# A recommendation tower: sixteen tables picked in two float32r parts, dot products ahead of the layers, pairs over DRAM

**Profiler page.** How to read it: one execution, slowest core, us unless ns; L and a number is a source line. 1 busy time by engine, 2 the same in 40 slices (tenths; PEclk the granted TensorE clock), 3 DMA queues, 4 the chain that set the end, 5 groups by cost and what they waited for, 6 DMA issues and landing times.

```text
span 157.9 us, 3004 instructions
## 1 busy us (share of the span) xinstructions
PE 133.4 (84%) x1222; PEld 93.3 (59%) x1222; DVE 87.0 (55%) x218; ACT 51.4 (33%) x124; POOL 80.4 (51%) x88
## 2 busy tenths in 40 slices
PE   0059999999999999999889999799877988427994
PEld 0024455455454545545388998699767976327992
DVE  1399999999889889491029505402732033552010
ACT  3130351352253135203149922001643014662001
POOL 3777777777777878777754763772700000000000
PEclk9999999999999999999999999999999999995699
DMA  3992765765764675999220210220200000000000
GB/s 80 324 362 57 210 162 190 250 182 130 252 198 115 225 250 128 223 405 325 54 65 24 53 51 19 59 60 18 50 21 0 4 0 0 4 0 0 0 0 1
DMA packets 7023, 17.97 MB, mean 114 GB/s; under 512 B 1873, under 2 KB 2513, under 8 KB 6866
## 3 DMA queue, kind: packets, MB, share of 16 engines
q1 hardware_dynamic: 4450, 12.54, 24.3%
q0 software_dynamic: 2560, 5.25, 12.7%
HBM read 17.78 MB, written 0.00 MB: 113 GB/s over the span
## 4 chain that ended last, share of the span: by engine, by line
PE 78%; DVE 9%; ACT 7%; DMA 3%; issue 2%; SPq 1%; DVEq 0%
PE pick_ps L360 41%; PE pick_ps L394 16%; PE dot_ps L382 9%; ACT feat L267 5%; DVE feat L138 4%; PE turn_ps L369 3%; DMA table<-picked 3%; DVE h L208 3%; PE dot_ps L394 2%; PE turn_ps L394 2%; ACT emb L267 1%; PE pick_ps L406 1%; PE pick_ps L433 1%; DVE rest L191 1%; DVE low L194 1%
## 5 line engine op out<-in xcount | busy, mean ns | idle before, releaser
L179 POOL DMA_INDIRECT rows<-tables,row_no x80 | 79.5, 994 | 32.9 <-issue 21.6
L360 PE MATMUL pick_ps<-onehot,table 128*128 128x512 bf16 x98 | 37.8, 386 | 9.5 <-DVE onehot L204 9.5
L360 PE MATMUL pick_ps<-onehot,low 128*128 128x512 bf16 x98 | 37.7, 385 | 0.0
L360 PE MATMUL pick_ps<-onehot,rest 128*128 128x512 bf16 x98 | 37.7, 385 | 0.0
L204 DVE TENSOR_SCALAR onehot<-pick_id,own_row 128x512 bf16<-128x512 f16 x98 | 31.7, 389 | 0.6 <-PE pick_ps L360 0.4
L138 DVE COPY feat<-dot_ps 16x128 f32<-16x128 f32 (+3 forms) x72 | 19.9, 276 | 21.2 <-PE dot_ps L382 20.3
L394 PE MATMUL pick_ps<-feat,w_sb 128*128 128x128 f32 x208 | 26.0, 289 | 4.0 <-ACT feat L267 4.0
L267 ACT ACTIVATE emb<-pick_ps 128x512 f32<-128x512 f32 x12 | 13.0, 1079 | 47.9 <-PE pick_ps L360 47.9
L394 PEld LDWEIGHTS pick_ps<-feat,w_sb 128*128 128x128 f32 x208 | 25.2, 203 | 4.6 <-ACT feat L267 4.3
L360 PEld LDWEIGHTS pick_ps<-onehot,table 128*128 128x128 bf16 x98 | 9.7, 99 | 20.2 <-issue 9.5
L267 ACT ACTIVATE feat<-dot_ps 16x128 f32<-16x128 f32 (+3 forms) x72 | 18.3, 254 | 10.1 <-PE dot_ps L382 9.4
(11 more groups left out here) (32 smaller groups left out, 40.8 us busy)
## 6 DMA issues: line engine op xcount, KB each, us to landing
table<-picked SPq DMA_DIRECT2D x11, 512.0 KB, 3.7
pick_id_sb<-pick_ids SPq DMA_DIRECT2D x12, 256.0 KB, 4.5
w_sb<-w SPq DMA_DIRECT2D x1, 2048.0 KB
rows<-tables,row_no POOLq DMA_INDIRECT x80, 2.9
table<-picked SPq DMA_DIRECT2D x1, 640.0 KB, 5.2
w_sb<-w SPq DMA_DIRECT2D x1, 512.0 KB
feat<-context SPq DMA_DIRECT2D x1, 256.0 KB, 6.9
id_sb<-row_ids SPq DMA_DIRECT2D x1, 80.0 KB, 1.9
```

Of the source, the lines that this page charges most:

```text
L179: pool.indirect_dma_start(rows[:, k % ROWS_HELD, i, :], None, tables, bass.IndirectOffsetOnAxis(ap=row_no[:, c:c + 1], axis=0)).then_inc(r ...
L360: last = pe.matmul(out, part[:, at, D * k:D * (k + 1)], onehot[:, c % HOT, :], start=(k == 0 and m == 0), stop=(k == KR[t] - 1 and m == le ...
```

**Starting point.**

| what | before |
|---|---|
| time, median of 3 runs (lowest to highest) | 161.6 us (160.29 to 162.75) |
| the profiled execution: its own time / its span | 159.73 us / 157.9 us |
| busy in the span: PE, DVE, ACT, POOL | 133.4, 87.0, 51.4, 80.4 us |
| first matmul of the first pick starts | 9.52 us |
| end of the last pick / its copy into `emb` / first dot product | 78.48 / 79.53 / 79.58 us |
| dot products of one group of 64 samples on PE | 2.0 to 2.2 us |
| issue of one gather in an undisturbed stretch, and the gap after it | 0.94 us, 0.30 us |
| transposes of one turn | 0.44 to 0.59 us |
| granted clock of PE over the span | 0.978 |

**Computes.**

```python
e = jnp.stack([tbl_0[ids[:, 0]], ..., tbl_31[ids[:, 31]]], axis=1)   # 512 x 32 x 128
dot = jnp.einsum('bnd,bmd->bnm', e, e)
iu, ju = jnp.triu_indices(32, k=1)
h = jnp.concatenate([dot[:, iu, ju], dense_ctx], axis=1)             # 512 x (496 + 16)
h = jnp.maximum(h @ W_top1 + b_top1, 0.0)                            # 512 wide
h = jnp.maximum(h @ W_top2 + b_top2, 0.0)                            # 256 wide
y = h @ W_top3                                                       # 512 x 1
```

**Patch.** Sixteen tables are picked (138 chunks of 128 rows, where it was 98). ACT rounds each table to float32r (`high`), DVE subtracts that from the table (`low`), and PE does two float32r matmuls to a chunk. The one-hot matrices are float32r too; ACT makes the last one of each table, by an absolute value and a Relu, and DVE the others. The picked ids come as int16, with no conversion. The first table is loaded and split in pieces of two chunks. 64 gathers remain, in 16 turns: 12 of them between picks, 4 between dot groups. All dot groups run after the picks. The dots of a block of 128 samples are copied to `dot_sb`, stored to DRAM as 32 rows of 32, with the 16 context values behind them, and read back as rows of 33, of which 16 columns hold each pair once; so layer 1 contracts over 4 chunks of 128. The three layers run on two halves of 256 samples, after all dots. The diff, cut to its core (lines that were taken out are mostly left away; they are in the kernel above):

```diff
-PICK = 12
+PICK = 16
...
+PIECE = 2
+PIECES0 = KR[0] // PIECE
 TB = 4
+SUB = P // TB
+NB = B // SUB
+TABLES_HELD, IDS_HELD, HOT, ROWS_HELD = 3, 4, 12, 8
+TURN_WITH = [1, 3, 4, 6, 7, 9, 10, 11, 12, 13, 14, 15]
...
+GRP, BLK, HALF = 64, 128, 256
+GROUPS, BLOCKS = B // GRP, B // BLK
...
+PAIR_K = 16
+PC = F * PAIR_K // P
...
+        less_row = sb("less_row", [P, len(STEPS), KRMAX], f32)
+        pick_id = sb("pick_id", [P, IDS_HELD, B], i16)
...
+        high = sb("high", [P, TABLES_HELD, KRMAX * D], f32r)
+        low = sb("low", [P, TABLES_HELD, KRMAX * D], f32r)
+        onehot = sb("onehot", [P, HOT, B], f32r)
+        away = sb("away", [P, B], f32)
+        dot_sb = sb("dot_sb", [P, 2, F, BLK // 4], f32)
+        pairs = sb("pairs", [P, BLOCKS, 4, PC, BLK // 4], f32)
+        w1_sb = sb("w1_sb", [P, PC, H1], f32)
...
+        turn_ps = [pb(f"turn_ps{i}") for i in range(2)]
+        dot_ps = [[pb(f"dot_ps{i}{j}") for j in range(2)] for i in range(2)]
+        pick_ps = [pb(f"pick_ps{i}") for i in range(2)]
+        h1_ps = [[pick_ps[n // 2][:, HALF * (n % 2):HALF * (n % 2 + 1)] for n in range(N1)],
+                 [dot_ps[0][n // 2][:, HALF * (n % 2):HALF * (n % 2 + 1)] for n in range(N1)]]
+        h2_ps = [[turn_ps[n][:, 0:HALF] for n in range(N2)], [dot_ps[1][n][:, 0:HALF] for n in range(N2)]]
+        y_ps = [pick_ps[0][0:1, 0:HALF], pick_ps[1][0:1, 0:HALF]]
+        dot_out = [nc.dram_tensor(f"dot_out{r}", (4, F * (F + 1), BLK // 4), f32).ap() for r in range(BLOCKS)]
...
+        def parts_made(t):
+            return PIECES0 + t
+        def copy_dots(copy, grp, quads):
+            at = GRP // 4 * (grp % 2)
             for s in quads:
+                for j in range(2):
+                    in_ = dot_ps[grp % 2][j][32 * s:32 * s + 32, :].rearrange("p (g f) -> p f g", f=2 * F)
+                    last = copy(dot_sb[32 * s:32 * s + 32, grp // 2 % 2, :, at + 8 * j:at + 8 * (j + 1)],
+                                in_[:, F * (s % 2):F * (s % 2) + F, :])
             return last
...
+            def pick_ids_load(t):
                 if t >= IDS_HELD:
+                    sp.wait_ge(onehot_ready, CHUNK0[t - IDS_HELD + 1] - (t - IDS_HELD + 1))
+                    sp.wait_ge(last_onehot_ready, t - IDS_HELD + 1)
+                sp.dma_start(pick_id[:, t % IDS_HELD, :],
                              pick_ids[t:t + 1, :].broadcast_to([P, B])).then_inc(pick_ids_in[t], 16)
+            def table_load(t):
                 if t >= TABLES_HELD:
+                    sp.wait_ge(low_ready, parts_made(t - TABLES_HELD))
                 sp.dma_start(table[:, t % TABLES_HELD, 0:width(t)],
                              picked[P * CHUNK0[t]:P * CHUNK0[t + 1], :].rearrange("(p k) d -> p (k d)", k=KR[t])
                              ).then_inc(table_in[t], 16)
+            sp.dma_start(id_sb[:, :, :], row_ids).then_inc(row_ids_in, 16)
+            first = picked[0:P * KR[0], :].rearrange("(p k) d -> p (k d)", k=KR[0])
+            n = PIECE * D
+            for j in range(PIECES0):
+                sp.dma_start(table[:, 0, n * j:n * (j + 1)], first[:, n * j:n * (j + 1)]).then_inc(piece_in[j], 16)
+                if j == 0:
+                    pick_ids_load(0)
+            for t in range(1, PICK):
+                pick_ids_load(t)
+                table_load(t)
+                if t == 5:
+                    for r in range(BLOCKS):
+                        sp.dma_start(dot_out[r][:, F * F:F * F + CTX, :], context[r]).then_inc(context_in, 16)
+                    sp.dma_start(small_sb[:, :], small).then_inc(weights_in, 16)
+                elif t in (7, 9):
+                    c = t - 7
+                    sp.dma_start(w1_sb[:, c:c + 2, :], w1[:, c:c + 2, :]).then_inc(weights_in, 16)
+                elif t == 11:
+                    sp.dma_start(w2_sb[:, :, :], w2.rearrange("(c p) n -> p c n", p=P)).then_inc(weights_in, 16)
+            sp.wait_ge(context_in, 16 * BLOCKS)
+            for r in range(BLOCKS):
+                sp.wait_ge(dots_act, 2 * r + 2)
+                sp.wait_ge(dots_dve, 2 * r + 2)
+                sp.dma_start(dot_out[r][:, 0:F * F, :].rearrange("s (a j) g -> s a (j g)", j=F),
+                             dot_sb[:, r % 2, :, :].rearrange("p j g -> p (j g)")).then_inc(dots_stored[r], 16)
+                sp.wait_ge(dots_stored[r], 16)
+                skewed = dot_out[r].rearrange("s (a x) g -> a s x g", x=F + 1)
+                for q in range(4):
+                    sp.dma_start(pairs[32 * q:32 * q + 32, r, :, :, :].rearrange("a s c g -> a s (c g)"),
+                                 skewed[:, :, 1 + PC * q:1 + PC * (q + 1), :].rearrange("a s c g -> a s (c g)")
+                                 ).then_inc(pairs_in[r], 16)
+            sp.wait_ge(y_copied, 2)
...
+            def split_low(t, a, b):
+                at = t % TABLES_HELD
+                dve.tensor_tensor(low[:, at, a:b], table[:, at, a:b], high[:, at, a:b],
                                   ALU.subtract).then_inc(low_ready, 1)
+            def make_onehots(t, k0, k1):
+                i = STEPS.index(KR[t])
+                for k in range(k0, k1):
                     c = CHUNK0[t] + k
                     if c >= HOT:
                         dve.wait_ge(picked_done, c - HOT + 1)
+                    dve.tensor_scalar(onehot[:, c % HOT, :], pick_id[:, t % IDS_HELD, :], own_row[:, i, k:k + 1],
+                                      None, ALU.is_equal).then_inc(onehot_ready, 1)
...
+            for j in range(PIECES0):
+                make_onehots(0, PIECE * j, min(PIECE * (j + 1), KR[0] - 1))
+                dve.wait_ge(high_ready, j + 1)
+                split_low(0, PIECE * D * j, PIECE * D * (j + 1))
+            for t in range(1, PICK):
+                dve.wait_ge(high_ready, parts_made(t))
+                if t >= TABLES_HELD:
+                    dve.wait_ge(picked_done, CHUNK0[t - TABLES_HELD + 1])
+                split_low(t, 0, width(t))
+                dve.wait_ge(pick_ids_in[t], 16)
+                make_onehots(t, 0, KR[t] - 1)
+            for grp in range(GROUPS):
+                dve.wait_ge(dots, grp + 1)
+                if grp >= 4:
+                    dve.wait_ge(dots_stored[grp // 2 - 2], 16)
+                copy_dots(dve.tensor_copy, grp, (2, 3)).then_inc(dots_dve, 1)
...
+            def split_high(t):
+                act.wait_ge(table_in[t], 16)
+                if t >= TABLES_HELD:
+                    act.wait_ge(picked_done, CHUNK0[t - TABLES_HELD + 1])
+                at = t % TABLES_HELD
+                copy(high[:, at, 0:width(t)], table[:, at, 0:width(t)]).then_inc(high_ready, 1)
+            def make_last_onehot(t):
+                i, k, c = STEPS.index(KR[t]), KR[t] - 1, CHUNK0[t + 1] - 1
                 act.wait_ge(pick_ids_in[t], 16)
+                if t == 0:
+                    act.wait_ge(less_row_ready, len(STEPS))
+                else:
+                    act.wait_ge(last_onehot_ready, t)
+                act.activation(away[:, :], pick_id[:, t % IDS_HELD, :], ACT.Abs,
+                               bias=less_row[:, i, k:k + 1]).then_inc(away_ready, 1)
+                act.wait_ge(away_ready, t + 1)
+                if c >= HOT:
+                    act.wait_ge(picked_done, c - HOT + 1)
+                act.activation(onehot[:, c % HOT, :], away[:, :], ACT.Relu, bias=1.0, scale=-1.0
+                               ).then_inc(last_onehot_ready, 1)
...
+            for j in range(PIECES0):
+                act.wait_ge(piece_in[j], 16)
+                n = PIECE * D
+                copy(high[:, 0, n * j:n * (j + 1)], table[:, 0, n * j:n * (j + 1)]).then_inc(high_ready, 1)
+            make_last_onehot(0)
+            split_high(1)
+            make_last_onehot(1)
+            split_high(2)
             for t in range(PICK):
+                if t + 2 < PICK:
+                    make_last_onehot(t + 2)
                 pick_out(t)
                 if t + 3 < PICK:
+                    split_high(t + 3)
+                if t in TURN_WITH:
+                    emb_out(TURN_WITH.index(t))
...
             def pick(t):
                 if t >= 2:
                     pe.wait_ge(pick_emb_ready, t - 1)
+                if t:
+                    pe.wait_ge(low_ready, parts_made(t))
                 at, out = t % TABLES_HELD, pick_ps[t % 2][:, :]
                 for k in range(KR[t]):
                     c = CHUNK0[t] + k
+                    if t == 0 and k % PIECE == 0:
+                        pe.wait_ge(low_ready, k // PIECE + 1)
+                    if k < KR[t] - 1:
+                        pe.wait_ge(onehot_ready, c + 1 - t)
+                    else:
+                        pe.wait_ge(last_onehot_ready, t + 1)
+                    pe.matmul(out, high[:, at, D * k:D * (k + 1)], onehot[:, c % HOT, :],
+                              start=(k == 0), stop=False)
+                    pe.matmul(out, low[:, at, D * k:D * (k + 1)], onehot[:, c % HOT, :],
```

(237 more changed lines are left out.)

148 lines of the change are left out of this document (15 added, 133 removed).

**Predicted.** PE was taken to bound the kernel in the picks, with DVE and ACT nearly as loaded: picks to 77 us, dots to 97, DRAM trip to 108, then layer 1 7, layer 2 7, the rest 5: 127 us, range 116 to 150.

**After the run.** New time over old: 1.0492, so slower.

| what | before | after |
|---|---|---|
| time, median (lowest to highest), 10 runs each | 161.61 us (159.12 to 162.86) | 170.77 us (167.36 to 171.62) |
| ratio after / before, 95% interval | | 1.0492 (1.0347 to 1.0636) |
| the profiled execution: its own time / its span | 159.73 / 157.9 us | 170.26 / 168.4 us |
| the picks end on PE | 78.5 us | 90.3 us |
| layer 1 of the last samples starts | 143.2 us | 147.7 us |

The change made the kernel slower: its shortest run here (167.36 us) is longer than the longest before (162.86 us).

A forecast was written before the change was run, and what follows sets the result against it.

The forecast's parts named there:

- the trip over DRAM a store and loads of about 4 us each, some 9 us: After the last dots are copied out: storing them to DRAM and loading them back, about 4 us each, some 9 us.
- the 11 forecast: From the end of the dots at 97 us to 108: copying out the last dots 1.6 us, store and loads some 9.
- The 64 gathers ... end at 87 us and hold back only the last turn: Gathers beside and after the picks: 1.27 us each with their gap, ending at 87 us, delaying only the last turn.
- 97 was forecast: End of the dots: after the picks, a copy of 1 us and eight dot groups of 2.11 us with four turns.
- 19 for the layers: After the trip over DRAM: second half's layer 1 7 us, layer 2 of both halves 7, relus, layer 3 and store 5.
- I put the end of the picks at 77 us: PE alone could end its picks at 70 us; with PE, DVE and ACT evenly loaded and waiting for each other, 77 us.
- layer 1 of 256 samples: Layer 1 of the second half, after the trip over DRAM: 7 us by the earlier column rate; the first half's hides.
- Layer 2 of both halves: Near the kernel's end, after layer 1 of the second half: 7 us for both halves together.
- The forecast's way to a slower kernel, float32r at half rate: Picks on PE: float32r at half the bfloat16 rate, picks alone 120 us, kernel near 175 us; slower by over 2%: 0.13.
- one-hots at 0.6 us: Milder miss on DVE: one-hots of 4-byte output at 0.6 us, picks ending near 100 us, kernel near 147 us.

**Why the prediction was wrong.**

The prediction was 127 us, faster; the change measured 170.77 us against 161.61, ratio 1.0492.

**The main cause is the store of the dot products to DRAM, confined to four of the 16 DMA engines.** Each 512 KB store took 10.0 to 11.3 us, at a DMA share of 0.22 to 0.24 where no gathers ran beside it, because the outermost dimension of its DRAM side has size 4. With the same bytes stored in four transfers of 32 rows each (called the spread store below), the share rose to 0.65 and above, a block's store took 3.5 to 4.2 us, and the kernel took 142.69 us, 0.8887 of the kernel before. With four transfers that kept the outermost 4, the share stayed at 0.25 and the kernel took 159.35 us. Between the profiles of the changed kernel and of the spread store lie 27.8 us; 3.8 of them lie in the picks, which ended earlier with the same code, and the rest behind the picks.

**The step that failed first: "the trip over DRAM a store and loads of about 4 us each, some 9 us".** The 4 us came from a table load of the same size, 3.7 us, which spreads over 128 rows. A duration was carried from one transfer to another by its bytes alone; the diff showed the shape that told them apart. With the spread store, the way from the last dot product (113.0 us) to the last pairs in place (121.3 us) took 8.4 us against the 11 forecast, copying included: the term was sized for the transfer that the kernel did not make.

**The same step counted one trip, and there are four in a row.** SyncE waits for a block's store before it issues the loads, and issues the loads before it looks at the next block. In the changed kernel four trips took 97.0 to 147.6 us, 50.6 us, behind dot products that were over at 117.8 us. Even with the store spread and the gathers early (one-hots cut to 64 columns), four trips took 27 us and ended 14.6 us after the last dot product. What overlapping the trips would give, no run shows.

**"The 64 gathers ... end at 87 us and hold back only the last turn" failed.** A gather took 1.33 us, not 0.99, so they ran until after 106 us. GpSimd's issue was held while VectorE made float32r one-hots from int16 ids: gathers of 3.60 us ended 0.1 us after a run of seven one-hots, and once the one-hots were over, each gather took 0.94 us. With the store spread and one-hots of 64 columns, which leaves out most of the picked values, the median gather took 0.945 us, PE waited for none, and the kernel took 138.91 us. The Trainium skill, "SBUF — State Buffer", section "🔬 SBUF: two separate sides", says that VectorE in a two-port mode locks GpSimd out of a port pair it shares, and that gathers then wait for their descriptors; the trace agrees that the gathers wait for VectorE, but in which mode the one-hots ran no run shows. The kernel before, with bfloat16 one-hots from float16, was nearly free of it (0.94 us a gather between 27 and 40 us, where VectorE was busy for 12.90 of 13.00 us). Whether the wider output or the integer input made the difference, no run separates.

The slow store held gathers back as well. The four that the turn at 108.5 us waited for were issued by 102.5 us and landed 6 us later, when the first store ended (108.3 us); with the spread store the same four landed 2 us after their issue.

With the store spread and the one-hots left wide (142.69 us), the late gathers held the dots: they ended at 113.0 us where 97 was forecast, and the rest of that sum, 8 us for the trip (11 forecast) and 19 for the layers, held. The gathers alone do not account for the 16 us, though. With them on time the kernel still took 138.91 us against the 127 forecast, because the four trips in a row then held the end.

**"I put the end of the picks at 77 us" was 13 us short**, though its rates were nearly right: 0.23 us a matmul (0.216 assumed for float32r, which no row had shown; about 3 us over 276) and 0.41 us a one-hot in a run of seven (0.39 assumed). Before two turns PE stood 6.4 us for gathers, 5.25 of them at 42 us; after that stand the granted clock was 0.50 from 48.4 to 51.9 us, the level of 1.2 GHz, and a matmul took 0.43 us. Five short waits for ScalarE's copy of a finished pick cost PE another 2.0 us. With one-hots of 64 columns, which freed VectorE as well as the gathers, the picks ended at 81.3 us.

**What held.** With the store spread, layer 1 of 256 samples took 7.14 us at a granted clock of 1.00 (forecast 7), but 8.70 us in the changed kernel, where PE had stood for 15.2 us before it and the granted clock was 0.82 while it ran. Layer 2 of both halves took 6.9 us (forecast 7). The forecast's way to a slower kernel, float32r at half rate, did not happen, and by its own terms (5, 120 and 5 us for the picks, 50 behind them) it adds up to 180 us and not 175; one-hots at 0.6 us did not happen either. The outcome was slower for a reason that the forecast did not name.

**What to carry to other kernels.**

Read a DMA's two access patterns before you give it a time from another of the same size: here the outermost dimension, 4 or 32, decided how many engines carried it, and a DMA share stuck at 0.25 was the sign. Count how often a round trip over DRAM is made in series by the engine that issues it, not only the last one. A transfer on few engines also delays others that need them: here gathers landed 6 us after their issue instead of 2. New types for a VectorE operation can cost VectorE little (0.41 us a one-hot instead of 0.33) and still slow the gathers that GpSimd issues beside it; look at GpSimd's durations, not at the busy share.

**What was not expected of the hardware.**

- Four DMA engines carried the same 512 KB at 62 to 66 GB/s in one transfer with 4 KB rows, and at 77 to 89 GB/s in four with 1 KB rows, at the same share of about 0.25.
- One-hots of float32r from int16 ran at 0.41 us each for 512 columns (2.85 us for seven) and drew gathers out to 3.60 us; one-hots of bfloat16 from float16 ran at 0.33 us (2.64 us for eight) and left them at a median of 0.94 us.
- A float32r matmul of 128 by 128 by 512 took 0.23 us, a bfloat16 one 0.216 us.
- While one store of 512 KB held four engines, gathers issued beside it landed 6 us after their issue; beside the store that was spread over more engines, 2 us.
